# A graph network on one core: SyncE fetches some source tiles row by row, and the ring of gathered tiles is cut to 16 slots

## The chip, the cores and the metric

The kernel runs on one core of a Trainium2 chip. The metric is the device time of one execution in microseconds (us). A core has TensorE (PE in the profile; its weight loads are PEld), VectorE (DVE), ScalarE (ACT), GpSimd (POOL) and SyncE (SP). SyncE computes nothing: it waits on semaphores and starts DMA transfers. GpSimd starts the indirect DMAs, which fetch rows by a list of indices.

## What is computed

A graph has 6250 nodes with 256 features each and 100,000 edges sorted by destination. Three layers run one after the other, and a layer needs the nodes' rows that the layer before it wrote:

```python
ew = edge_attr @ edge_w + edge_b
for l in range(3):
    residual = x
    msg = relu(x[src] * ew)
    out = 0
    for i in range(3):                                  # edge types
        h = segment_sum(msg * rel_masks[i][:, None], dst, n) * inv_cnt[i][:, None]
        out = out + h @ weights[l, i]
    out = out + x @ roots[l] + biases[l]
    x = residual + relu(out)
result = layernorm(x_in + x)
```

## The kernel before

The edges are cut into 782 tiles of 128, and two tiles are a pair, so each layer has 391 pairs (`NP`). A loop over steps q runs on every engine, written out in full, and the engines meet through semaphores alone. For pair q the work is this.

- POOL (`gather`, L692 to L702) issues one indirect DMA per tile. It fetches 128 rows `x[src]` of 1 KB each into a slot of the ring `xg`, which has XR = 20 slots, so ten pairs. Before it, L695 waits until the pair that used the slot XR tiles earlier has been collected (`s_sc`). POOL does nothing else in the three layers: it runs through the 2346 tiles in order, as fast as it can and as the slots come free. The first twelve tiles of the second and third layers are read from a copy (`others`), which lacks the last block of nodes; from tile twelve on POOL waits for the last store of the layer before (`s_xo`, L718).
- PE makes the edge weights `ew` of the pair (L867) from `at`, a transposed attribute tile, which in layers 1 and 2 SP reloads from DRAM two groups of two pairs ahead (`reload_attr`, L574).
- DVE waits for both gathers (`s_g`, L1298) and multiplies `xg` by `ew` (L1300). ACT applies the ReLU (L791). PE adds up the messages by destination and type with selector matrices (L911, `collect`), which frees the slots. DVE adds the result to the sums (L1138).
- Every six or more steps a block of 128 nodes is finished: `turn_x`, `mix` (L961), a few DVE operations, and SP stores the block (`store`, L594 and L597) and loads the next blocks (`load_x`, L580; `load_x0`, L586 in layer 2).

SP's program (L617 to L663) goes through the same steps in order. In layer 0 an even step has `load_attr` (L562, four groups ahead) and `keep_attr` (L568); in layers 1 and 2 it has `reload_attr`. The block loads and stores lie between. Every wait on SP holds back all that follows it on SP.

DVE, which needs node numbers as addresses, loads four of them into registers with one instruction every second step (L1274) and works out an address from one of them for each tile (a register operation at L1138).

Of the kernel before, what the change touches and what calls it, by code (L numbers as in the profile page):

```python
# [62 lines left out]
def gnn_program(nc, x_in, src, dst, edge_attr, edge_type, weights, roots, biases, edge_w, edge_b,  # L63
# [8 lines left out]
    NT = 782  # L72
    LAST = E - 128 * (NT - 1)
    NP = NT // 2
# [5 lines left out]
    NB = 49  # L80
    NLAST = N - 128 * (NB - 1)
    NG = NQ = 196
    XR, SR, TR, AR = 20, 8, 3, 6
    XB, XT, TB = 4, 2, 4
    PAD = 1000000
    BR = 196
# [10 lines left out]
    xs = [x_in, x1, x2, out]  # L97
    others = [None, y1, y2]
    AHEAD = 6

    order, _, _, blocks, starts, first = plan()

# [13 lines left out]
    with ctx:  # L116
# [13 lines left out]
        lo = sb("lo", [128, NT])  # L130
        hb = sb("hb", [128, NT], BF16)
        xg = sb("xg", [128, XR, D])
        S = sb("S", [128, SR, WK])
        at = sb("at", [128, TR, 512], F32R)
        hs = sb("hs", [128, 3, 4, 64])
# [71 lines left out]
        s_z0 = sem("s_z0")  # L207
        s_flag = sem("s_flag")
        s_g = sems("s_g", XR)
        s_e, s_m, s_r, s_S, s_sc, s_acc = (sem(n) for n in ("s_e", "s_m", "s_r", "s_S", "s_sc", "s_acc"))  # L210
        s_an = sems("s_an", 3)
        s_hi, s_lo, s_tr, s_atc = sem("s_hi"), sem("s_lo"), sem("s_tr"), sem("s_atc")
# [38 lines left out]
        def attrs(g):  # L251

            return 16 * (g // 3 + 1) + (16 if g % 3 == short % 3 and g >= short else 0)

        def starting(q, lag):

# [287 lines left out]
        def _(eng):  # L544
# [60 lines left out]
            load_attr(2)  # L605
            eng.dma_start(idx[:, 0:2], src_t[:, 0:2]).then_inc(s_src, 16)

            def load_sources(l):
                for k in hosts_k:
                    eng.wait_ge(s_d1, NB * l + k + 1)  # L610
                for j in range(2 * AHEAD):
                    a = 128 * tile(j)
                    n = min(128, E - a)
                    eng.dma_start(hot(j)[:, 0:n].bitcast(I32), src[a:a + n].rearrange("(q p) -> q p", q=1)
                                  .broadcast_to([128, n])).then_inc(s_br0, 16)

            def fast():  # L617
                for l in range(L):
                    late = (13, 9, 15)[l]
                    for q in range(-4, end):  # L620
                        if l == 0 and q % 2 == 0:
                            if 3 <= q // 2 + 4 < NG:
                                load_attr(q // 2 + 4)
                            if 0 <= q // 2 < NG:
                                keep_attr(q // 2)
                        if l and q % 2 == 0 and TR <= q // 2 + 2 < NG:
                            reload_attr(l, q // 2 + 2)
                        if l < L - 1 and q == NP:
                            for i in range(0 if l else TR):
                                eng.wait_ge(s_ao[i], 16 * uses(1, i, TR, NG))  # L630
                            for g in range(TR):
                                reload_attr(l + 1, g)
                        if q == 0:
                            for i in range(TB if l else 0):
                                eng.wait_ge(s_xo[i], 16 * uses(l, i, TB, NB))
                            for k in range(XB if l else 0):
                                load_x(l, k)
                            if l == L - 1:
                                load_x0(0)
                                load_x0(1)  # L640
                        if l == 0 and q in (1, 3, 5, 7):
                            load_x(l, q // 2)
                        if l == 0 and q in (2, 4, 6, 8, 10):
                            load_weights(l, q // 2 - 1)
                        if l == 0 and q == 20:
                            eng.wait_ge(s_zc, 1)
                            for y in (y1, y2):
                                eng.dma_start(y[N - 128:N - 127, :].rearrange("a (p c) -> (a p) c", c=2),
                                              zcol[:, :]).then_inc(s_zr, 16)
                        if q == 8 and l:  # L650
                            eng.wait_ge(s_rd, NB * l)
                            for i in range(R + 2):
                                load_weights(l, i)
                        if q == 370 and l < L - 1:
                            load_sources(l)
                        for k in starting(q, 8 if l else 12):
                            if k + XB < NB:
                                load_x(l, k + XB)
                        for k in starting(q, 9):
                            if l == L - 1 and k + 2 < NB:  # L660
                                load_x0(k + 2)
                        for k in starting(q, late):
                            store(l, k)  # L663

            both(eng, "sync", fast)
            for i in range(TB):
# [4 lines left out]
        def _(eng):  # L671
# [18 lines left out]
                                  base=b, pattern=[[-1, 128]], channel_multiplier=1).then_inc(s_df, 1)  # L690

            def gather(l, j):  # L692
                n = l * NT + j
                if n >= XR:
                    eng.wait_ge(s_sc, 2 * ((n - XR) // 2 + 1))  # L695
                if l and j < 2 * AHEAD:
                    rows_in, rows_at = others[l], idx2[:, 1, j:j + 1]
                else:
                    rows_in, rows_at = xs[l], idx[:, tile(j):tile(j) + 1]
                eng.indirect_dma_start(  # L700
                    out=xg[:, n % XR, :], out_offset=None, in_=rows_in,
                    in_offset=bass.IndirectOffsetOnAxis(ap=rows_at, axis=0)).then_inc(s_g[n % XR], 16)  # L702

            eng.wait_ge(s_src0, 32)
            for j in range(2 * AHEAD):
# [3 lines left out]
            def fast():  # L709
                for l in range(L):  # L710
                    if l:
                        eng.wait_ge(s_zr, 32)
                        eng.wait_ge(s_i2, 6)
                        for i in range(TB):
                            eng.wait_ge(s_yo[i], 16 * twice(NB * l, i))
                        for j in range(2 * AHEAD):
                            gather(l, j)
                        for i in range(TB):  # L718
                            eng.wait_ge(s_xo[i], 16 * uses(l, i, TB, NB))
                    for j in range(2 * AHEAD, NT):  # L720
                        gather(l, j)

            both(eng, "gpsimd", fast)

# [2 lines left out]
        def _(eng):  # L727
# [49 lines left out]
            def fast():  # L777
                for l in range(L):
                    for q in range(-6, end):
                        Q = l * NP + q  # L780
                        if q == NP - 1:
                            eng.wait_ge(s_m1, l + 1)
                            v = xg[:, (2 * Q) % XR, :]
                            eng.activation(v, v, ACT.Relu).then_inc(s_r1, 1)
                            eng.wait_ge(s_m, Q + 1)
                            v = xg[:, (2 * Q + 1) % XR, :]
                            eng.activation(v, v, ACT.Relu).then_inc(s_r, 1)
                        elif 0 <= q < NP:
                            eng.wait_ge(s_m, Q + 1)
                            v = xg[:, (2 * Q) % XR:(2 * Q) % XR + 2, :]  # L790
                            eng.activation(v, v, ACT.Relu).then_inc(s_r, 1)  # L791
                        if l == 0 and q % 2 == 0 and 1 <= (q + 2) // 2 < NG:
                            attr_copy((q + 2) // 2)
# [43 lines left out]
        def _(eng):  # L837
# [50 lines left out]
            def collect(l, q):  # L888
# [16 lines left out]
                for i in range(2):  # L905
# [3 lines left out]
                        eng.wait_ge(s_acc, 2 * V)  # L909
                    for h in range(2):  # L910
                        last = eng.matmul(sums_bank(l, q, i)[:, 192 * i + 96 * h:192 * i + 96 * h + 96],  # L911
                                          xg[:, n % XR, 128 * h:128 * h + 128], S[:, slot(l, 2 * q + i), :],
                                          start=True, stop=True)
                    last.then_inc(s_sc, 1)

# [84 lines left out]
        def _(eng):  # L1000
# [119 lines left out]
                                  ALU.is_equal).then_inc(s_hot, 1)  # L1120

            def first_rows(l, q):
                v = xg[:, (2 * (l * NP + q)) % XR:(2 * (l * NP + q)) % XR + 2, :]
                n = AHEAD * (l - 1) + q + 1
                eng.wait_ge(s_fx, n)
                eng.tensor_tensor(v, v, pD[q % 2][:, :].rearrange("p (i d) -> p i d", i=2), ALU.add).then_inc(s_fa, 1)
                eng.wait_ge(s_fa, n)
# [138 lines left out]
            def fast():  # L1266
                for l in range(L):
                    todo = {}
                    for q in range(-6, end):
# [14 lines left out]
                        if q == NP - 1:  # L1284
                            eng.wait_ge(s_e, Q + 1)
                            for i in range(2):
                                n = 2 * Q + i
                                eng.wait_ge(s_g[n % XR], 16 * (n // XR + 1))
                                v = xg[:, n % XR, :]
                                eng.tensor_tensor(v, v, pE[Q % 2][:, 256 * i:256 * i + 256],  # L1290
                                                  ALU.mult).then_inc(s_m if i else s_m1, 1)
                        elif 0 <= q < NP:
                            for i in range(2):
                                n = 2 * Q + i
                                eng.wait_ge(s_g[n % XR], 16 * (n // XR + 1))
                            if l and q < AHEAD:
                                first_rows(l, q)
                            eng.wait_ge(s_e, Q + 1)  # L1298
                            v = xg[:, (2 * Q) % XR:(2 * Q) % XR + 2, :]
                            eng.tensor_tensor(v, v, pE[Q % 2][:, :].rearrange("p (i d) -> p i d", i=2),  # L1300
                                              ALU.mult).then_inc(s_m, 1)
                        if q == 2 and l:
# [94 lines left out]
```

## Time and profile before

| | us |
|---|---|
| median of 3 runs | 2966.34 (2965.96 to 2968.15) |
| the profiled execution | 2967.96 |
| its span, first to last instruction | 2966.2 |
| busy: PE, DVE, POOL, ACT | 2606.5, 2139.6, 2234.6, 1279.8 |
| mean granted TensorE clock | 0.968 of full speed |

The profile is of one execution. It lists groups of instructions with their busy time, mean duration and the idle time before them, with what ended that idle time. Queues that compute nothing (SP) have no busy time: there the durations of the DMA instructions and the waits are read. "Issue" as the end of an idle time means that nothing the profile shows was waited for.

### The profile page before, as it was taken

The page shows a single profiled execution, that of the slowest core. Times are in us where ns is not written, and L with a number is a line of the kernel's source. Part 1 is how long each engine was busy: PE and PEld are TensorE (multiplying, and loading weights), DVE is VectorE, ACT ScalarE, POOL GpSimd, SP SyncE. Part 2 cuts the span into 40 slices and gives each one's busy share as a digit, 9 for nine tenths or more (in the row PEclk, how much of TensorE's full clock was granted, in tenths as well). Part 3 has the DMA queues.
Part 4 walks back from the last instruction along what each step waited for, and adds up shares of the span by engine and source line. Part 5 has one row for each costly group of instructions (what it writes and reads, how often), then busy time and mean ns, then how long its engine had stood idle before and what let it go on. Part 6 is the DMA issues. An engine that isn't in the chain of part 4 may idle for free.

```text
span 2966.2 us, 59909 instructions
## 1 busy us (share of the span) xinstructions
PE 2606.5 (88%) x18436; PEld 2398.4 (81%) x18436; DVE 2139.6 (72%) x6028; ACT 1279.8 (43%) x2738; POOL 2234.6 (75%) x2364
## 2 busy tenths in 40 slices
PE   7999999999999888888888888888888888888887
PEld 6988888988899777778787787778877787788776
DVE  6877777877778766666666666677767767777776
ACT  6767776777666422233333333223223223333232
POOL 7777777777777777777777777777777777777776
PEclk9999999999999999999999999999899999999999
DMA  7665666666666545555555555555555555555554
GB/s 175 164 167 161 167 167 165 167 168 166 166 167 175 170 147 153 148 153 152 154 153 152 152 153 151 163 155 155 150 148 153 153 153 153 153 154 150 154 151 120
DMA packets 334989, 465.42 MB, mean 157 GB/s; under 512 B 158995, under 2 KB 221646, under 8 KB 334670
## 3 DMA queue, kind: packets, MB, share of 16 engines
q0 software_dynamic: 112608, 307.65, 36.8%
q1 hardware_dynamic: 221244, 153.70, 17.8%
q8 instruction: 156, 2.56, 0.3%
q14 instruction: 163, 1.34, 0.1%
q10 hardware_dynamic: 818, 0.18, 0.0%
HBM read 403.94 MB, written 57.36 MB: 156 GB/s over the span
## 4 chain that ended last, share of the span: by engine, by line
PE 46%; DMA 19%; POOL 16%; issue 12%; DVE 5%; ACT 1%; DVEq 0%; ACTq 0%; POOLq 0%
PE bank L911 22%; POOL xg L700 16%; DMA xg<-x,idx 14%; PE bank L961 10%; PE bank L867 10%; DMA xg<-in_x_dram,idx 5%; DVE xg L1300 2%; PE bank L846 2%; DVE acc L1138 2%; ACT at L753 1%; PE bank L936 1%; DVE t L1155 1%; PE bank L903 1%; DMA at<-attr_t 0%; PE bank L884 0%
## 5 line engine op out<-in xcount | busy, mean ns | idle before, releaser
L700 POOL DMA_INDIRECT xg<-x,idx x1540 | 1464.0, 951 | 469.5 <-issue 331.4
L791 ACT ACTIVATE xg<-xg 128x512 f32<-128x512 f32 x1170 | 737.5, 630 | 1642.8 <-DVE xg L1300 1636.7
L911 PE MATMUL bank<-S,xg 128*128 128x96 f32 x9384 | 1322.4, 286 | 138.3 <-DVE acc L1138 102.0
L911 PEld LDWEIGHTS bank<-S,xg 128*128 128x128 f32 x9384 | 1183.2, 197 | 215.8 <-ACT xg L791 181.1
L1300 DVE TENSOR_TENSOR xg<-xg,bank 128x512 f32<-128x512 f32 x1170 | 802.7, 686 | 742.6 <-issue 341.5
L867 PE MATMUL bank<-wsb,at 128*128 128x256 f32 x4692 | 911.3, 317 | 152.5 <-DVE xg L1300 126.1
L700 POOL DMA_INDIRECT xg<-in_x_dram,idx x782 | 745.4, 953 | 238.7 <-issue 173.2
L867 PEld LDWEIGHTS bank<-wsb,at 128*128 128x128 f32 x4692 | 684.2, 196 | 234.6 <-DVE xg L1300 90.4
L1138 DVE TENSOR_TENSOR acc<-acc,bank 128x192 f32 x2346 | 812.9, 347 | 37.2 <-PE bank L911 18.7
L961 PE MATMUL bank<-W,acc 128*128 128x256 f32 (+1 forms) x1764 | 491.6, 402 | 0.8 <-DVE acc L1138 0.7
L961 PEld LDWEIGHTS bank<-W,acc 128*128 128x128 f32 (+1 forms) x1764 | 378.0, 254 | 1.3 <-DVE acc L1138 1.1
L1097 DVE TENSOR_TENSOR S<-bank,kr 128x384 f32<-128x384 f32 x588 | 322.9, 549 | 0.7 <-issue 0.7
L812 ACT ACTIVATE oh_a<-iota,lo 128x128 bf16<-128x128 bf16 x782 | 266.1, 388 | 0.0
L1155 DVE SCALAR_TENSOR_TENSOR t<-bank,inv,t 128x256 f32<-128x256 f32 (+1 forms) x441 | 209.0, 474 | 11.7 <-PE bank L961 11.3
L961 PE MATMUL bank<-W,xT 128*128 128x256 f32 (+1 forms) x588 | 165.8, 407 | 0.0
L846 PE MATMUL bank<-ident,hs 128*64 128x128 f32 x782 | 121.9, 280 | 24.3 <-ACT xT L799 14.0
L961 PEld LDWEIGHTS bank<-W,xT 128*128 128x128 f32 (+1 forms) x588 | 108.8, 203 | 9.9
L753 ACT ACTIVATE at<-bank 64x512 fp32r<-64x512 f32 x196 | 112.6, 574 | 9.1 <-PE bank L846 9.1
L846 PEld LDWEIGHTS bank<-ident,hs 128*64 128x64 f32 x782 | 86.7, 121 | 29.3 <-DVE hs L1012 17.2
L903 PE MATMUL bank<-oh_b,oh_a 128*128 128x12 bf16 x782 | 80.2, 174 | 8.8 <-issue 7.9
L763 ACT ACTIVATE acc<-zcol 128x768 f32<-128x768 f32 (+1 forms) x98 | 81.2, 831 | 10.8 <-PE bank L961 10.8
L936 PE MATMUL bank<-ident,xblk 128*128 128x128 f32 (+1 forms) x294 | 59.5, 286 | 24.2 <-ACT at L753 24.1
(75 smaller groups left out, 749.7 us busy)
## 6 DMA issues: line engine op xcount, KB each, us to landing
at<-attr_t SPq DMA_DIRECT2D x390, 128.0 KB
attr_t<-at SPq DMA_DIRECT2D x195, 128.0 KB
xg<-x,idx POOLq DMA_INDIRECT x1540
xg<-in_x_dram,idx POOLq DMA_INDIRECT x782
hs<-in_edge_attr_dram SPq DMA_DIRECT2D x194, 64.0 KB
x<-t SPq DMA_DIRECT2D x96, 128.0 KB
xblk<-x SPq DMA_DIRECT2D x96, 128.0 KB
y<-t SPq DMA_DIRECT2D x94, 128.0 KB
```

The source lines that it names most:

```text
L700: eng.indirect_dma_start(out=xg[:, n % XR, :], out_offset=None, in_=rows_in, in_offset=bass.IndirectOffsetOnAxis(ap=rows_at, axis=0)).then ...
L753: eng.activation(at[0:64, g % TR, 0:w], pT[0:64, 0:w], ACT.Copy).then_inc(s_atc, 1)
L791: eng.activation(v, v, ACT.Relu).then_inc(s_r, 1)
L812: eng.activation(oh_a[:, j % AR, :], iota[:, 1:129], ACT.Sign, bias=lo[:, tile(j):tile(j) + 1]).then_inc(s_oh, 1)
L846: last = eng.transpose(pT[0:64, 128 * i:128 * i + 128], hs[:, g % 3, i, :], ident[:, :])
L867: last = eng.matmul(pE[Q % 2][:, 256 * i:256 * i + 256], at[:, sl, c:c + 128], wsb[:, p, :], start=(p == 0), stop=(p == 1))
L911: last = eng.matmul(sums_bank(l, q, i)[:, 192 * i + 96 * h:192 * i + 96 * h + 96], xg[:, n % XR, 128 * h:128 * h + 128], S[:, slot(l, 2 * ...
L961: last = eng.matmul(o, a, W[:, 2 * (r % 4) + h, :], start=(h == 0), stop=(h == 1))
L1097: eng.tensor_tensor(S[:, at4:at4 + w, :], steps_of[:, 1:WK + 1].unsqueeze(1).to_broadcast([128, w, WK]), kr[:, c:c + w].unsqueeze(2).to_br ...
L1138: eng.tensor_tensor(a, a, sums_bank(l, q, i)[:, 192 * i:192 * i + 192] .rearrange("p (h w) -> p h w", h=2), ALU.add).then_inc(s_acc, 1)
L1155: return eng.scalar_tensor_tensor(tt, products(k, m), inv[0:n, 3 * blocks[k] + r:3 * blocks[k] + r + 1], tt, ALU.mult, ALU.add)
L1300: eng.tensor_tensor(v, v, pE[Q % 2][:, :].rearrange("p (i d) -> p i d", i=2), ALU.mult).then_inc(s_m, 1)
```

## The change

SP takes over part of the gathering. In layer 0 five of the 391 pairs (92, 165, 238, 311, 384), in layers 1 and 2 six each (72, 134, 197, 259, 321, 384) are left out of POOL's list. SP fetches their rows with one plain DMA per row: 256 DMAs per pair, 4352 in all. For eight rows at a time SP loads eight node numbers from SBUF (`rown`) into registers. The rows of a pair are spread over the steps before its use (from step 12 in layer 0, from step 2 in the others), and the last is asked for eight steps (`LEAD`) before the step that uses the pair. They land in a buffer `xr` of two pairs of their own. The four slots of `xr` come out of the ring, which goes from 20 to 16 slots. The ring's places are counted over the pairs that are left, so POOL goes on in order without gaps. DVE, ACT and PE take their operands from `xr` for those pairs; DVE then waits once, for 256 increments of 16. At step 0 SP also loads the node numbers of the ten distinct pairs, with one DMA each.

```diff
-    XR, SR, TR, AR = 20, 8, 3, 6
+    XR, SR, TR, AR = 16, 8, 3, 6
+    LEAD = 8
+    def spread(n, begin):
+        return [begin + (NP - 7 - LEAD - begin) * (i + 1) // n + LEAD for i in range(n)]
+    sync_from = [12, 2, 2]
+    by_sync = [spread(n, a) for n, a in zip((5, 6, 6), sync_from)]
...
+        xr = sb("xr", [128, 2 * 2, D])
+        rown = sb("rown", [128, 128], I32)
...
+            def load_row_numbers():
+                for i, p in enumerate(pairs):
+                    a = 128 * tile(2 * p)
+                    eng.dma_start(rown[2 * i:2 * i + 2, :], src[a:a + 256].rearrange("(q p) -> q p", q=2)).then_inc(s_rn, 16)
+            def fetch_rows(l, q):
+                a, n = sync_from[l], len(by_sync[l])
+                todo = [min(256 * n, max(0, 256 * n * (p - a) // (NP - 7 - LEAD - a))) for p in (q, q + 1)]
+                for r in range(*todo):
+                    i, m = divmod(r, 256)
+                    u = sync_pair(l, i)
+                    p = 2 * pairs.index(by_sync[l][i]) + m // 128
+                    if u == 0 and m == 0:
+                        eng.wait_ge(s_rn, 16 * len(pairs))
+                    if u >= 2 and m == 0:
+                        eng.wait_ge(s_sc, collected_pair(u - 2))
+                    if m % 8 == 0:
+                        _, vals = nc.values_load_multi_w_load_instructions(
+                            rown[p:p + 1, m % 128:m % 128 + 8], engines=[mybir.EngineType.SP], min_val=0, max_val=N - 1,
+                            skip_runtime_bounds_check_because="a source is a node's number")
+                        numbers.update({m + j: v for j, v in enumerate(vals)})
+                    eng.dma_start(xr[m % 128:m % 128 + 1, 2 * (u % 2) + m // 128, :],
+                                  xs[l][bass.ds(numbers.pop(m), 1), :]).then_inc(s_row[l][u % 2], 16)
...
+                        if l == 0 and q == 0:
+                            load_row_numbers()
...
                         for k in starting(q, late):
                             store(l, k)
+                        fetch_rows(l, q)
...
             def gather(l, j):
-                n = l * NT + j
-                if n >= XR:
-                    eng.wait_ge(s_sc, 2 * ((n - XR) // 2 + 1))
+                G = ring_place[l * NP + j // 2]
+                c = 2 * G + j % 2
+                if c >= XR:
+                    eng.wait_ge(s_sc, 2 * (in_ring[G - XR // 2] + 1))
...
                     for j in range(2 * AHEAD, NT):
-                        gather(l, j)
+                        if j // 2 not in by_row[l]:
+                            gather(l, j)
```

## Rows read from the trace of the kernel before

**Rows 1.** Groups on POOL: form xcount | busy us, mean ns | idle before, ended by.

```profile
L700 POOL DMA_INDIRECT xg<-x,idx x1540 | 1464.0, 951 | 469.5 <-issue 331.4 <-PE bank L911 138.1
L700 POOL DMA_INDIRECT xg<-in_x_dram,idx x782 | 745.4, 953 | 238.7 <-issue 173.2 <-PE bank L911 64.6 <-DMA idx<-in_src_t_dram 0.5
L700 POOL DMA_INDIRECT xg<-y,idx x24 | 22.7, 948 | 7.3 <-issue 5.8 <-PE bank L911 1.5
```

**Rows 2.** Waits: who, for whom: us in total, times, longest us.

```profile
POOL xg L700 <- issue: 510.4, 1674, 0.3
DVE xg L1300 <- DMA xg<-x,idx: 279.5, 304, 3.5
POOL xg L700 <- PE bank L911: 204.2, 670, 0.3
```

**Rows 3.** Timeline of POOL, its start, the second layer, its end: start, duration (us).

```profile
4.30 1.10 POOL L700 DMA_INDIRECT xg<-in_x_dram,idx  x1 [0.53 <-DMA idx<-in_src_t_dram]
...
1003.14 0.95 POOL L700 DMA_INDIRECT xg<-x,idx  x1 [0.30 <-issue]
...
2950.40 0.95 POOL L700 DMA_INDIRECT xg<-x,idx  x1 [0.30 <-issue]
```

**Rows 4.** Three stretches, one per layer: length, busy us (x instructions), clock, DMA.

```profile
47.00:950.00 903.00, 843.38 (x6694) 796.60 (x6692) 698.64 (x2311) 628.64 (x1570) 683.78 (x720) 0.98 0.61 165
1005.00:1935.00 930.00, 807.98 (x5336) 729.46 (x5335) 632.20 (x1546) 283.64 (x469) 704.11 (x742) 0.97 0.52 154
1988.00:2918.00 930.00, 797.89 (x5327) 730.73 (x5327) 666.38 (x1772) 281.80 (x515) 704.27 (x741) 0.96 0.52 152
```

**Rows 5.** Waits of SP's queue in the stretch of layer 0 (47 to 950 us).

```profile
SPq L562 <- PE bank L846: 629.1, 178, 8.5
SPq L568 <- ACT at L753: 13.2, 25, 1.3
```

**Rows 6.** The same in the stretch of layer 1 (1005 to 1935 us).

```profile
SPq L574 <- PE bank L867: 592.2, 143, 7.2
SPq L580 <- DVE t L1194: 178.0, 45, 5.3
```

**Rows 7.** The same in the stretch of layer 2 (1988 to 2918 us).

```profile
SPq L574 <- PE bank L867: 386.4, 124, 8.0
SPq L580 <- DVE t L1194: 139.7, 44, 5.4
SPq L594 <- ACT t L774: 136.4, 23, 7.8
SPq L586 <- DVE t L1199: 122.9, 46, 6.0
```

**Rows 8.** DMA instructions by line: duration ns min/median/max, first and last start.

```profile
L614 SPq DMA_DIRECT2D acc<-in_src_dram x24: 432/432/520, 941.3 to 1921.3; - x24
L580 SPq DMA_DIRECT2D xblk<-x x98: 265/338/449, 1000.6 to 2887.7; - x98
L580 SPq DMA_DIRECT2D xblk<-in_x_dram x45: 583/584/1607, 82.3 to 936.8; - x45
L733 ACTq DMA_DIRECT2D acc<-in_L_gnn_edge_b_dram x1: 537/537/537, 2.7 to 2.7; - x1
```

**Rows 9.** Timeline of SP: the short last block (106 rows) of layer 0 is stored.

```profile
1047.14 0.29 SPq L594 DMA_DIRECT2D x<-t  x1
1047.47 0.37 SPq L597 DMA_DIRECT2D y<-t  x1
```

**Rows 10.** Register instructions on DVE by line, as in Rows 8.

```profile
L1274 DVEq TENSOR_LOAD <-brow x588: 339/560/1221, 15.0 to 2952.0; - x196
L1138 DVEq FUSED_REGOPS  x2346: 46/46/46, 20.6 to 2956.3; - x196
```

**Rows 11.** Timeline of PE and POOL early in layer 2 (pair 4's collect, tile 24).

```profile
1995.55 1.33 PE L911 MATMUL bank<-S,xg 128*128 128x96 f32 x8
...
1999.40 0.95 POOL L700 DMA_INDIRECT xg<-x,idx  x1 [0.30 <-issue]
```

**Rows 12.** Timeline of SP: the last store of layer 0.

```profile
997.92 0.34 SPq L594 DMA_DIRECT2D x<-t  x1
```

More of the change, by code:

```diff
@@ L209, in gnn_program @@
         s_g = sems("s_g", XR)
+        s_rn = sem("s_rn")
+        s_row = [sems(f"s_row{l}_", 2) for l in range(L)]
         s_e, s_m, s_r, s_S, s_sc, s_acc = (sem(n) for n in ("s_e", "s_m", "s_r", "s_S", "s_sc", "s_acc"))
@@ L253, in attrs, with sync_pair, rows_of, tile_rows @@
             return 16 * (g // 3 + 1) + (16 if g % 3 == short % 3 and g >= short else 0)
+        by_row = [sorted(by_sync[l]) for l in range(L)]
+        in_ring = [l * NP + q for l in range(L) for q in range(NP) if q not in by_row[l]]
+        ring_place = {Q: i for i, Q in enumerate(in_ring)}
+        assert all(AHEAD <= p < NP - 1 and p // 2 != short for p in sum(by_row, []))
+        assert all(len(set(p)) == len(p) for p in by_row)
+        def sync_pair(l, i):
+            return sum(len(p) for p in by_sync[:l]) + i
+        def rows_of(Q):
+            l, q = divmod(Q, NP)
+            if q in by_sync[l]:
+                c = 2 * (sync_pair(l, by_sync[l].index(q)) % 2)
+                return xr[:, c:c + 2, :]
+            c = 2 * ring_place[Q] % XR
+            return xg[:, c:c + 2, :]
+        def tile_rows(n):
+            return rows_of(n // 2)[:, n % 2, :]
+        def wait_rows(eng, n):
+            l, q = divmod(n // 2, NP)
+            if q in by_sync[l]:
+                i = by_sync[l].index(q)
+                eng.wait_ge(s_row[l][sync_pair(l, i) % 2], 16 * 256 * (i // 2 + 1))
+            else:
+                c = 2 * ring_place[n // 2] + n % 2
+                eng.wait_ge(s_g[c % XR], 16 * (c // XR + 1))
         def starting(q, lag):
@@ L606, in _, with collected_pair @@
             eng.dma_start(idx[:, 0:2], src_t[:, 0:2]).then_inc(s_src, 16)
+            pairs = sorted(set(sum(by_row, [])))
+            def load_row_numbers():
+                for i, p in enumerate(pairs):
+                    a = 128 * tile(2 * p)
+                    eng.dma_start(rown[2 * i:2 * i + 2, :], src[a:a + 256].rearrange("(q p) -> q p", q=2)).then_inc(s_rn, 16)
+            numbers = {}
+            def fetch_rows(l, q):
[16 more added lines that the diff above has]
+                                  xs[l][bass.ds(numbers.pop(m), 1), :]).then_inc(s_row[l][u % 2], 16)
+            def collected_pair(u):
+                l = max(k for k in range(L) if sync_pair(k, 0) <= u)
+                return 2 * (l * NP + by_sync[l][u - sync_pair(l, 0)] + 1)
             def load_sources(l):
@@ L700, in gather @@
                 eng.indirect_dma_start(
-                    out=xg[:, n % XR, :], out_offset=None, in_=rows_in,
-                    in_offset=bass.IndirectOffsetOnAxis(ap=rows_at, axis=0)).then_inc(s_g[n % XR], 16)
+                    out=xg[:, c % XR, :], out_offset=None, in_=rows_in,
+                    in_offset=bass.IndirectOffsetOnAxis(ap=rows_at, axis=0)).then_inc(s_g[c % XR], 16)
             eng.wait_ge(s_src0, 32)
@@ L782, in fast @@
                             eng.wait_ge(s_m1, l + 1)
-                            v = xg[:, (2 * Q) % XR, :]
+                            v = tile_rows(2 * Q)
                             eng.activation(v, v, ACT.Relu).then_inc(s_r1, 1)
                             eng.wait_ge(s_m, Q + 1)
-                            v = xg[:, (2 * Q + 1) % XR, :]
+                            v = tile_rows(2 * Q + 1)
                             eng.activation(v, v, ACT.Relu).then_inc(s_r, 1)
@@ L789, in fast @@
                             eng.wait_ge(s_m, Q + 1)
-                            v = xg[:, (2 * Q) % XR:(2 * Q) % XR + 2, :]
+                            v = rows_of(Q)
                             eng.activation(v, v, ACT.Relu).then_inc(s_r, 1)
@@ L911, in collect @@
                         last = eng.matmul(sums_bank(l, q, i)[:, 192 * i + 96 * h:192 * i + 96 * h + 96],
-                                          xg[:, n % XR, 128 * h:128 * h + 128], S[:, slot(l, 2 * q + i), :],
+                                          tile_rows(n)[:, 128 * h:128 * h + 128], S[:, slot(l, 2 * q + i), :],
                                           start=True, stop=True)
@@ L1122, in first_rows @@
             def first_rows(l, q):
-                v = xg[:, (2 * (l * NP + q)) % XR:(2 * (l * NP + q)) % XR + 2, :]
+                v = rows_of(l * NP + q)
                 n = AHEAD * (l - 1) + q + 1
@@ L1286, in fast @@
                             for i in range(2):
-                                n = 2 * Q + i
-                                eng.wait_ge(s_g[n % XR], 16 * (n // XR + 1))
-                                v = xg[:, n % XR, :]
+                                wait_rows(eng, 2 * Q + i)
+                                v = tile_rows(2 * Q + i)
                                 eng.tensor_tensor(v, v, pE[Q % 2][:, 256 * i:256 * i + 256],
@@ L1292, in fast @@
                         elif 0 <= q < NP:
-                            for i in range(2):
-                                n = 2 * Q + i
-                                eng.wait_ge(s_g[n % XR], 16 * (n // XR + 1))
+                            for i in range(1 if q in by_row[l] else 2):
+                                wait_rows(eng, 2 * Q + i)
                             if l and q < AHEAD:
@@ L1298, in fast @@
                             eng.wait_ge(s_e, Q + 1)
-                            v = xg[:, (2 * Q) % XR:(2 * Q) % XR + 2, :]
+                            v = rows_of(Q)
                             eng.tensor_tensor(v, v, pE[Q % 2][:, :].rearrange("p (i d) -> p i d", i=2),
```

## The prediction

> **What bounds the kernel now.** I read the groups on POOL first, because the change takes work from POOL. The three groups of gathers hold 1464.0 + 745.4 + 22.7 us of busy time and 469.5 + 238.7 + 7.3 us of idle time [rows 1]: 2947.6 us for 2346 gathers, 1.256 us each. The reader is to see that this idle time is no waiting. In the list of waits its longest piece is 0.3 us, the same whether "issue" or a collect on PE is named as its end [rows 2], so 0.30 us is what POOL spends between two gathers anyway, and the ring never held it up. The timeline says the same: from the first gather at 4.30 us to the last at 2950.40 there are 2345 periods of 1.2564 us with no gap at the changes of layer [rows 3]. POOL runs for 2947 of the 2966.2 us and sets the end. The others follow: DVE sits waiting for a gather to land 304 times in two layers [rows 2], and PE, the next busiest, is busy 843 of 903 us in layer 0 and 808 and 798 of 930 us in the others [rows 4], where two gathers (one pair) take 2.51 us.
>
> **Taken from POOL.** 17 pairs, 34 gathers, at 1.2564 us: 42.7 us, all of it on the path that sets the end. The waits in front of POOL's other gathers are as many as before, so I change nothing in their period.
>
> **Put on SP: how much room.** SP has no busy time, but its waits are its room. In the stretch of layer 0 it waits 629.1 + 13.2 = 642 us of 903 [rows 5], in layer 1 592.2 + 178.0 = 770 of 930 [rows 6], in layer 2 386.4 + 139.7 + 136.4 + 122.9 = 785 [rows 7]. The stretches cover nearly all steps in which rows are fetched: 903 / 2.513 = 359 steps of 1280 / 364 = 3.52 rows, 1263 rows; 930 / 2.513 = 370 steps of 1536 / 374 = 4.11 rows, 1520 rows. A pace 1.45% quicker takes 13 us of room from each. So a row may cost SP (642 - 13) / 1263 = 0.498 us, (770 - 13) / 1520 = 0.498 us and (785 - 13) / 1520 = 0.508 us. In layer 0 there is one more charge. A block load right behind the attribute store takes 0.584 us there, against 0.338 us in the other layers [rows 8]; if whatever comes behind that store pays this 0.25 us, it falls on a row about 180 times, 45 us, and the room shrinks to (629 - 45) / 1263 = 0.463 us. SP is being filled to the brim, and the whole case hangs on what a row costs.
>
> **What a row costs SP.** It is one DMA instruction, one register operation and an eighth of a register load. No row DMA with an address from a register is in the trace. The nearest rows:
> - 128-row transfers one behind another (L614) take 0.432 us; a block load of layers 1 and 2, mostly behind an idle spell, takes 0.338 [rows 8].
> - The transfers of the short block, 106 rows, are cheaper: 0.265 us is the least of a load [rows 8], 0.29 and 0.37 us behind another [rows 9].
> - One transfer of a single row exists, the bias of the edge weights, issued by ACT among its first DMAs: 0.537 us [rows 8].
> - Gaps between DMA instructions are 0.04 us [rows 9]. A register operation takes 0.046 us and a load of four numbers 0.56 us at the median, 0.339 at the least [rows 10]. With a gap of 0.045 each, that is 0.09 us a row and, for one load per eight rows, (0.56 + 0.045) / 8 = 0.076 us; two loads of four would make it 0.15.
>
> Ends: 0.265 + 0.04 + 0.09 + 0.05 = 0.445 us, and 0.537 + 0.04 + 0.09 + 0.15 = 0.82 us; with 0.432 it is 0.64. I take the 106-row load at 0.265, because the step from 128 to 106 rows lowers the price by 0.07 to 0.14 us and one row lies beyond it on that side, while the 0.537 us stands in the first 5 us, where SP's own transfers are dear too. That gives 0.265 + 0.04 + 0.09 + 0.076 = 0.47 us; I work with 0.475. Layer 0 then lacks 0.012 x 1280 = 15 us, of which the lead of the loads swallows some (below); the other two layers have room.
>
> Against taking the cheap end speaks a rule of the Trainium skill, "DMA: Bandwidth & Descriptors", section "Rules for kernel authors": many small transfers are to be joined into a large one, since below 64 KB one pays mostly overhead. The trace agrees in so far as the one single row took no less than a tile, 0.537 us [rows 8]; by that the cost is 0.75 us and the time far over 3500. The same page, section "Why a DMA increments its semaphore by 16 and not by 1", adds that a transfer on fewer than 16 DMA engines makes the issuing queue write the missing increments itself; the 106-row transfers, cheaper in spite of it, do not bear out a surcharge.
>
> **What stands behind SP.** Everything SP issues later queues behind the rows: the attribute loads, block loads and stores. A reload for group g is issued when PE is at pair 2g - 5 and used at pair 2g, about five steps or 12.5 us on; with 4 us left for the landing (an estimate), SP may lag by about 8 us before PE waits. The longest waits that let SP run ahead are of 7 to 8.5 us [rows 5 to 7]. A shortfall up to 8 us in a layer costs nothing; more goes to the end in full, since rows and loads of the following steps are then late as well. The last row of a pair has eight steps, 20 us. Layer 0's shortfall costs 15 - 8 = 7 us by this; as an estimate I enter 3, because the 45 us above are themselves an upper bound of that charge.
>
> **The smaller ring.** Were the ring short by two pairs, POOL would wait for the collect of pair p - 8 in place of p - 10. The tightest place that I found is early in layer 2: tile 24's gather starts at 1999.40, and the pair it would then wait for, pair 4, is collected at 1995.55 + 1.33 = 1996.88 [rows 11]. 2.5 us are left at the worst; elsewhere the followers are one or two pairs behind. I cost the ring at nothing; if that cover goes, a few us per change of layer.
>
> **Ends of layers and the start.** Pair 384 gives the followers one pair more than POOL in the last seven, about 2 us of backlog, part of it still there at the end. The last store of layer 0 is issued at 997.92 [rows 12] and POOL's first gather that needs it starts at 1003.14 [rows 3]; 5.2 us that the landing has to fit in, so little is lost. The ten loads of node numbers at step 0 hold SP up by 10 x 0.47 = 4.7 us once, when the loads lead by several steps. Together I enter 2 us, bounds 0 and 8. Fewer operations on DVE (one wait for two) are worth nothing.
>
> **Sum.** Against the profiled execution: 2967.96 - 42.7 + 3 + 2 = 2930 us. The median of the runs lies 1.6 us lower: 2966.3 - 42.7 + 5 = 2929 us. The forecast's own range is 2919 (a period on POOL a shade shorter, no losses) to 2948.
>
> **The rivals.**
> - *SyncE becomes the bound (slower).* If a row costs c, the shortfalls are 1280 (c - 0.463) + 1536 (c - 0.498) + 1536 (c - 0.508), less three times 8 us of lead, against a gain of 42.7. They cancel at c = 0.507 us. From there each 0.01 us costs 43 us: 0.52 gives 2966 + 58 = 3024, 0.54 gives 3110, 0.64 over 3500. For it speak the 0.432 us of back-to-back transfers and the 0.537 us of the single row; against it the 0.29 us of the 106 rows, with which c is 0.50. Signs in the profile: SP hardly waits, DVE waits for row DMAs, PE for the attribute loads, and POOL for collects by microseconds.
> - *No change.* The same mechanism at c from 0.505 to 0.509: the shortfall eats the gain, about 2966.
> - *PE takes over in layer 0.* Its 843 us in 359 steps are 2.35 us a step, and the new pace is 2.476. If its short waits grow with the pace, the 12.6 us of the five pairs of layer 0 are lost: 2929 + 10 = 2939. Against it: 5% is still free, and the ring lets the followers fall behind and recover.
>
> **How the numbers follow.** The forecast, c below about 0.49, has 0.50; PE in layer 0 has 0.12; the cancelling case, with other losses of that size, 0.08; SyncE as the bound 0.30. Predicted is the forecast's 2929 us. The range runs from 2919 to 3050: it leaves out the slower half of the slow case. A measurement of this kernel can tell about 0.2% from no change, 6 us. Faster: 0.62, same 0.08, slower 0.30.
>
> **What would show it.** Right: POOL's gathers number 2312 at 1.256 us, with idle pieces still of 0.30 us; SP's row DMA lasts 0.26 to 0.30 us and eight rows with their load below 3.9 us; SP still has waits in each layer, fewest in layer 0. Wrong: a row DMA of 0.35 us or more, or a second register load, puts c past 0.51; then the step that failed is the price of a row. If rows cost less and POOL waits for collects by more than 0.3 us, it is the ring or the followers.

## The result: slower, SyncE sets the pace

The changed kernel takes 3127.85 us (median of 8 runs, 3121.82 to 3133.67) against 2967.79 us for the kernel before on the same chips (8 runs): a ratio of 1.0541, 95% interval 1.053 to 1.0552. The forecast was 2929 us, the range went to 3050. What happened is the rival in which SyncE becomes the bound.

The groups on POOL in the changed kernel, which answer to [rows 1] (L782 is the gather):

```profile
L782 POOL DMA_INDIRECT xg<-x,idx x1516 | 1435.3, 947 | 593.4 <-issue 333.1 <-PE bank L994 260.1 <-DMA y<-t 0.3
L782 POOL DMA_INDIRECT xg<-in_x_dram,idx x772 | 734.5, 951 | 300.7 <-issue 151.3 <-PE bank L994 149.1 <-DVE flag L1140 0.3
L782 POOL DMA_INDIRECT xg<-y,idx x24 | 22.7, 946 | 13.3 <-PE bank L994 8.5 <-issue 4.9
```

POOL did lose its 34 gathers (2312 are left) and a gather takes what it took. But the idle time before them has grown from 716 to 907 us, and the waits, answering to [rows 2], say for whom (who, for whom: us in total, times, longest):

```profile
POOL xg L782 <- issue: 489.3, 1597, 1.6
POOL xg L782 <- PE bank L994: 417.6, 713, 6.5
PEld bank L950 <- DMA at<-attr_t: 407.4, 228, 8.9
DVE xg L1381 <- PE bank L950: 355.9, 288, 8.4
PE bank L950 <- DMA at<-attr_t: 351.0, 202, 8.7
ACT hs L828 <- DMA hs<-in_edge_attr_dram: 270.2, 158, 7.0
```

POOL now waits up to 6.5 us for a collect (0.3 before). PE waits for the attribute tiles that SP reloads (8.7 us at the longest), in layer 0 ACT for the attributes that SP loads. DVE's wait for the gathers, 279.5 us in layers 1 and 2 before [rows 2], is not among the long ones any more: the tiles are there, the edge weights are not. The attribute tiles and the attributes that PE and ACT wait for are both loaded by SP.

SP's queue, its waits in the stretch of the rows of layer 0 (40 to 1040 us), which answer to [rows 5]:

```profile
SPq L613 <- ACT at L836: 20.2, 41, 3.2
SPq L607 <- PE bank L929: 10.6, 16, 2.5
SPq L674 <- PE bank L994: 2.3, 3, 0.8
```

33 us of waits are left of 642: SP is full. Its own instructions (min/median/max ns, first and last start; the lines for the rows of layer 0, of layer 1, of layer 2, and the register load):

```profile
L678 SPq FUSED_REGOPS  x1280: 37/37/48, 44.2 to 1024.8; - x183
L678 SPq MOVE xr<-in_x_dram x1280: 29/29/38, 44.3 to 1024.9; - x183
L678 SPq DMA_DIRECT2D xr<-in_x_dram x1280: 224/228/775, 44.4 to 1024.9; - x183
...
L678 SPq DMA_DIRECT2D xr<-x x1536: 224/228/418, 1064.1 to 2061.6; - x192
...
L678 SPq DMA_DIRECT2D xr<-x x1536: 224/228/337, 2098.8 to 3087.1; - x192
...
L674 SPq TENSOR_LOAD <-rown x544: 697/796/3240, 42.9 to 3083.2; - x182
```

The DMA of a row is cheap, 0.228 us. But each has a register operation and a MOVE in front of it, and a load of eight numbers takes 0.796 us. How they follow each other is seen in the chain of waits (start, duration, what), from 1503 to 1508 us:

```profile
1503.08 0.42 SPq L619
1503.49 0.05 issue
1503.68 0.28 SPq L678
1503.96 0.04 issue
1504.15 0.23 SPq L678
1504.37 0.04 issue
1504.55 0.23 SPq L678
...
1506.45 0.79 SPq L674
1507.40 0.26 SPq L678
1507.66 0.05 issue
1507.71 0.45 SPq L619
```

A row every 0.41 us (1504.15, 1504.55): 0.23 of DMA, 0.04 behind it, 0.14 for the register operation, the MOVE and their gaps, which the chain leaves out. With an eighth of the load, 0.82 / 8 = 0.10, that is 0.51 us undisturbed; a row behind another transfer or behind a load takes 0.26 to 0.28 instead of 0.23. Over a layer it is more: the rows of layer 0 take 980.5 us from the first to the last; SP's other work there was 903 - 642 = 261 us in 359 steps, so 265 in the 364 steps, and 33 us are waits: (980.5 - 265 - 33) / 1280 = 0.53 us a row, 0.56 if the waits are not taken off. The same for layers 1 and 2 with 997.5 and 988.3 us gives 0.53 to 0.55 and 0.52 to 0.55. Counted in the trace from the end of each instruction on SP to the end of the next, waits left out, a row takes 0.54 us in layer 0 and 0.53 in the others: 0.27 for the DMA, 0.15 for the register operation and the MOVE, 0.11 to 0.12 for its share of the load. The room was 0.498 to 0.508.

The stretches in which rows are fetched, with the granted clock of TensorE, answering to [rows 4]:

```profile
47.00:1020.00 973.00, 858.11 (x6751) 810.76 (x6750) 709.77 (x2335) 631.78 (x1583) 688.32 (x725) 0.97 0.58 156
1070.00:2060.00 990.00, 806.61 (x5308) 764.56 (x5307) 646.87 (x1540) 287.51 (x468) 696.12 (x737) 0.90 0.50 145
2105.00:3087.00 982.00, 809.15 (x5334) 765.86 (x5333) 686.19 (x1778) 285.57 (x517) 698.20 (x738) 0.90 0.50 146
```

### The profile page after: what moved, and what is told of

Read it like the earlier page. It is cut to its first block, busy times and chain, and to the rows that moved or that the text cites. A ratio compares the mean times of both kernels' runs of the same rounds, so it can differ in the third digit from the quotient of the medians.

```text
span 3123.2 us, 73485 instructions
## 1 busy us (share of the span) xinstructions
PE 2619.9 (84%) x18436; PEld 2474.1 (79%) x18436; DVE 2178.6 (70%) x6028; ACT 1285.0 (41%) x2738; POOL 2195.0 (70%) x2330
## 4 chain that ended last, share of the span: by engine, by line
SPq 46%; PE 24%; issue 14%; DMA 11%; ACT 3%; DVE 2%; DVEq 0%; ACTq 0%; POOL 0%
SPq L678 26%; PE bank L994 10%; SPq L674 9%; DMA at<-attr_t 7%; PE bank L950 7%; PE bank L1044 6%; SPq L619 3%; DMA hs<-in_edge_attr_dram 3%; SPq L625 2%; SPq L613 2%; SPq L639 1%; SPq L642 1%; SPq L607 1%; PE bank L929 1%; ACT oh_a L895 1%
## 5 line engine op out<-in xcount | busy, mean ns | idle before, releaser
L782 POOL DMA_INDIRECT xg<-x,idx x1516 | 1435.3, 947 | 593.4 <-issue 333.1
L874 ACT ACTIVATE xg<-xg 128x512 f32<-128x512 f32 x1153 | 723.1, 627 | 1477.0 <-DVE xg L1381 1469.8
L950 PE MATMUL bank<-wsb,at 128*128 128x256 f32 x4692 | 961.2, 330 | 367.3 <-DMA at<-attr_t 351.0
L994 PEld LDWEIGHTS bank<-S,xg 128*128 128x128 f32 x9248 | 1225.4, 206 | 10.5 <-ACT xg L874 6.1
L1381 DVE TENSOR_TENSOR xg<-xg,bank 128x512 f32<-128x512 f32 x1153 | 788.6, 684 | 431.9 <-PE bank L950 355.9
L950 PEld LDWEIGHTS bank<-wsb,at 128*128 128x128 f32 x4692 | 722.9, 206 | 448.3 <-DMA at<-attr_t 407.4
L782 POOL DMA_INDIRECT xg<-in_x_dram,idx x772 | 734.5, 951 | 300.7 <-issue 151.3
L1044 PE MATMUL bank<-W,xT 128*128 128x256 f32 (+1 forms) x588 | 193.5, 461 | 0.0
L1095 DVE TENSOR_TENSOR hs<-hs 128x128 f32<-128x128 f32 x196 | 57.5, 294 | 188.3 <-ACT hs L828 187.9
L828 ACT ACTIVATE hs<-hs 128x128 fp32r<-128x128 f32 x196 | 60.2, 308 | 270.5 <-DMA hs<-in_edge_attr_dram 270.2
L1044 PEld LDWEIGHTS bank<-W,xT 128*128 128x128 f32 (+1 forms) x588 | 126.2, 235 | 14.5
```

The source lines that it names most:

```text
L782: eng.indirect_dma_start(out=xg[:, c % XR, :], out_offset=None, in_=rows_in, in_offset=bass.IndirectOffsetOnAxis(ap=rows_at, axis=0)).then ...
L950: last = eng.matmul(pE[Q % 2][:, 256 * i:256 * i + 256], at[:, sl, c:c + 128], wsb[:, p, :], start=(p == 0), stop=(p == 1))
L1044: last = eng.matmul(o, a, W[:, 2 * (r % 4) + h, :], start=(h == 0), stop=(h == 1))
```

## The experiments

Two theories to begin with. A: SP's total per layer (rows and its own work) is longer than the steps take, and everything else waits for it. B: the cost is the smaller ring, the lateness of the rows, or the row transfers themselves. Each run is set against runs of the kernel before that were taken with it. The medians of these lie between 2960 and 2968 us, so where two experiments are compared, the ratios count.

**The ring alone.**

```diff
-    XR, SR, TR, AR = 20, 8, 3, 6      # in the kernel before
+    XR, SR, TR, AR = 16, 8, 3, 6
```

> The kernel before with a ring of 16 slots, nothing else changed; POOL gathers all tiles. Theory A (SyncE has no room for its rows: in the changed kernel it waits 139 us in all, against 2340 before): the ring does not matter, 2966 us within 6, POOL's idle pieces stay at 0.30 us. Theory B (the smaller ring is what costs: POOL waits 418 us for collects in the changed kernel): tens of us or more over 2966.

Measured: 2960.01 against 2959.95 us, ratio 1.000 (0.999 to 1.001). POOL's waits in that kernel:

```profile
POOL xg L700 <- issue: 505.7, 1660, 0.3
POOL xg L700 <- PE bank L911: 208.4, 684, 0.3
```

No piece is longer than 0.3 us. The ring of 16 slots costs nothing, as the prediction had it; the 6.5 us in the changed kernel come from late collects.

**Fewer rows.**

```diff
-    by_sync = [spread(n, a) for n, a in zip((5, 6, 6), sync_from)]
+    by_sync = [spread(n, a) for n, a in zip((4, 5, 5), sync_from)]
```

> The changed kernel with four pairs fetched row by row in layer 0 and five in each of the others, 3584 rows in place of 4352. In the changed kernel a row costs SyncE 0.55 us in layer 0 and 0.54 in the others, gaps and the eighth of a load included. Theory A: SyncE then needs 1024 x 0.55 + 262 = 825 us of the 900 of layer 0 and 1280 x 0.54 + 160 = 850 of 925 in the others, so it keeps pace, and 28 gathers less give 2966 - 35 + 3 = 2934 us. Theory B (the ring, or rows that land too late, or the row transfers slowing the gathers): it stays slower than 2966, by about 14/17 of 158 us, 3096.

Measured: 2925.43 against 2959.95 us, ratio 0.9884 (0.9868 to 0.9901). 34.5 us less, where 28 gathers are 35.2 us. The mechanism works as soon as SP has room. The rows of the three layers:

```profile
L678 SPq DMA_DIRECT2D xr<-in_x_dram x1024: 224/228/402, 45.2 to 951.6; - x171
...
L678 SPq DMA_DIRECT2D xr<-x x1280: 224/226/427, 991.9 to 1912.8; - x183
...
L678 SPq DMA_DIRECT2D xr<-x x1280: 224/228/302, 1959.0 to 2875.9; - x183
```

They last 906, 921 and 917 us: the pace of POOL, against 980, 998 and 988 in the changed kernel.

**All row DMAs, from fixed addresses.** The register load goes, and the source is a constant.

```diff
-                    if m % 8 == 0:
-                        _, vals = nc.values_load_multi_w_load_instructions(...)
-                        numbers.update(...)
                     eng.dma_start(xr[m % 128:m % 128 + 1, 2 * (u % 2) + m // 128, :],
-                                  xs[l][bass.ds(numbers.pop(m), 1), :]).then_inc(s_row[l][u % 2], 16)
+                                  xs[l][m:m + 1, :]).then_inc(s_row[l][u % 2], 16)
```

> The changed kernel with all its row DMAs, but from fixed addresses (rows 0 to 255 in place of the sources; so 34 tiles hold other rows than asked for): no register load, no register operation, no move. Theory A: a row costs 0.24 + 0.05 = 0.29 us, SyncE has room, 2966 - 43 + 3 = 2926 us. Theory B: the 4352 transfers, the ring and the lead are as in the changed kernel, about 3125 us.

Measured: 2921.87 against 2959.95 us, ratio 0.9871 (0.9851 to 0.9891), 38 us less. The 4352 transfers, the ring, the lead and the two-pair buffer are all as in the changed kernel. What is gone is the register work, and with it the whole loss; that the sources are also fixed rows instead of scattered ones is put aside by the next run. SP's timeline in that kernel (start, duration):

```profile
1402.17 0.45 SPq L619 DMA_DIRECT2D at<-attr_t  x1
1402.66 2.46 SPq L673 DMA_DIRECT2D xr<-x  x8
1405.17 0.45 SPq L619 DMA_DIRECT2D at<-attr_t  x1
```

Eight rows in 2.46 us, 0.31 each, with no MOVE.

**Byte offsets.** VectorE multiplies the node numbers by 1024 once, so the register holds the offset and the operation per row falls away; all outputs are as before.

```diff
+                        if l == 0 and q == 8:
+                            n_rows = 2 * len(set(sum(by_row, [])))
+                            eng.wait_ge(s_rn, 8 * n_rows)
+                            eng.tensor_scalar(rown[0:n_rows, :], rown[0:n_rows, :], 10, None,
+                                              ALU.logical_shift_left).then_inc(s_rs, 1)
...
-                        eng.wait_ge(s_rn, 16 * len(pairs))
+                        eng.wait_ge(s_rs, 1)
...
-                    eng.dma_start(xr[m % 128:m % 128 + 1, 2 * (u % 2) + m // 128, :],
-                                  xs[l][bass.ds(numbers.pop(m), 1), :]).then_inc(s_row[l][u % 2], 16)
+                    eng.dma_start(xr[m % 128:m % 128 + 1, 2 * (u % 2) + m // 128, :].bitcast(U8),
+                                  xs[l].rearrange("n d -> (n d)").bitcast(U8)[bass.ds(numbers.pop(m), 1024)]
+                                  .rearrange("(q p) -> q p", q=1)).then_inc(s_row[l][u % 2], 16)
```

> The changed kernel with node numbers multiplied by 1024 once on VectorE, so that a loaded register is the byte offset itself and the register operation of each row goes. Theory A: a row costs 0.54 - 0.04 - 0.04 = 0.46 us (0.48 in layer 0); SyncE needs 1280 x 0.48 + 262 = 876 of 900 us and 1536 x 0.46 + 160 = 867 of 925, it just keeps pace: 2926 to 2945 us. Theory B: nothing changes at the ring or the landing, about 3125 us.

Measured: 2920.85 against 2959.95 us, ratio 0.9866 (0.9849 to 0.9882). One register operation of 0.037 us and its gap, per row, is the difference between 5.4% slower and 1.3% faster; the rows come from the same scattered addresses as in the changed kernel. The rows of the three layers, and POOL's waits:

```profile
L680 SPq DMA_DIRECT2D xr<-in_x_dram x1280: 227/228/899, 44.7 to 951.1; - x183
...
L680 SPq DMA_DIRECT2D xr<-x x1536: 224/228/617, 990.4 to 1911.0; - x192
...
L680 SPq DMA_DIRECT2D xr<-x x1536: 227/228/394, 1957.4 to 2872.3; - x192
...
POOL xg L784 <- issue: 485.3, 1591, 0.6
POOL xg L784 <- PE bank L996: 219.2, 719, 0.3
```

39.1 us of the 42.7 arrive; 906 us for the rows of layer 0 is again POOL's pace.

**Layer by layer.** The counts (4, 6, 6) and (5, 5, 5) in the line above.

> Four pairs in layer 0, six in each of the others. Theory A, with the stretches from step 12 or 2 to step 376 in the changed kernel (975, 992 and 982 us against 903, 919 and 918 in the kernel with byte offsets): only layers 1 and 2 are short of room, 73 + 64 us less some 8 at the ends of the layers; from 2923 us (16 pairs, with room) that is 3050 us. If instead the shortage were one thing over the whole kernel (4096 rows in place of 4352), about 3060 minus nothing in layer 0: its stretch would be longer than 903 us as well.

> Five pairs in every layer. Theory A: only layer 0 is short of room, 72 us less 4 at its end; from 2924 us that is 2992 us, with the stretches of layers 1 and 2 at 919 us as with four, five and five pairs.

Measured: 3054.68 us with four, six and six, ratio 1.0293 (1.0272 to 1.0313), and 3002.11 us with five in each, 1.0116 (1.0095 to 1.0136), against 2967.59 us; 3050 and 2992 were reckoned. The rows of layers 0 and 1, first for four, six and six, then for five in each:

```profile
L678 SPq DMA_DIRECT2D xr<-in_x_dram x1024: 224/228/487, 43.8 to 950.7; - x171
...
L678 SPq DMA_DIRECT2D xr<-x x1536: 224/228/393, 991.0 to 1991.3; - x192
```

```profile
L678 SPq DMA_DIRECT2D xr<-in_x_dram x1280: 224/228/476, 43.9 to 1026.2; - x183
...
L678 SPq DMA_DIRECT2D xr<-x x1280: 224/228/392, 1065.5 to 1986.3; - x183
```

With four pairs the rows of layer 0 take 907 us and with five 982; those of layer 1 take 1000 us with six pairs and 921 with five. Each layer has its own limit, between the two counts, and a layer that keeps below it loses nothing to the one that doesn't.

**More lead.**

```diff
-    LEAD = 8
+    LEAD = 16
```

> The changed kernel with the last row asked for 16 steps ahead of its use in place of eight; the rows are spread over eight steps less in each layer. Theory A: not lateness but SyncE's total; the eight steps in which SyncE now fetches nothing are lost for it, about 8 x 2.05 = 16 us per layer: 3125 + 45 = 3170 us. Theory C (rows land too late for the step that uses them, lead too short): clearly faster than 3125 us.

Measured: 3162.04 us, ratio 1.0654 (1.0633 to 1.0676). Asking earlier makes it slower, by about the steps in which SP then fetches nothing: 34 us over the changed kernel's 3128, 45 were reckoned. Lateness against the lead was not the cause.

**A load for 32 rows.**

```diff
-                    if m % 8 == 0:
+                    if m % 32 == 0:
...
-                            rown[p:p + 1, m % 128:m % 128 + 8], engines=[mybir.EngineType.SP], ...
+                            rown[p:p + 1, m % 128:m % 128 + 32], engines=[mybir.EngineType.SP], ...
```

> The changed kernel with 32 node numbers per register load in place of eight (136 loads in place of 544). From one number 0.47 us, four 0.56, eight 0.80 I reckon on 2.1 us for 32, that is 0.067 a row in place of 0.10 to 0.115: a row at 0.52 us in layer 0 and 0.50 in the others. Theory A: SyncE's need 1280 x 0.52 + 262 = 928 against 903, 1536 x 0.50 + 160 = 928 against 919: 2921 + 25 + 9 + 9 = 2964 us, within 25. If the load's price did not matter: 3125 us.

Measured: 2946.08 against 2967.59 us, ratio 0.993 (0.9913 to 0.9946). The load, and the rows of the three layers:

```profile
L674 SPq TENSOR_LOAD <-rown x136: 2030/2172/2809, 43.1 to 2885.7; - x136
...
L678 SPq DMA_DIRECT2D xr<-in_x_dram x1280: 224/228/521, 46.1 to 965.1; - x183
...
L678 SPq DMA_DIRECT2D xr<-x x1536: 224/228/558, 1005.8 to 1939.7; - x192
...
L678 SPq DMA_DIRECT2D xr<-x x1536: 224/228/314, 1981.4 to 2903.8; - x192
```

2.172 us for 32 numbers, 0.068 each, where eight cost 0.796, 0.10 each. The 0.03 us a row are enough to turn the change into a small gain, 18 us under the reckoning. But SP still sets the pace: the rows take 919, 934 and 922 us, where they take 906, 921 and 915 with byte offsets, POOL still waits up to 5.5 us for a collect, and 21.5 of the 42.7 us arrive. The kernel sits close to the limit, a little beyond it.

**Both, and more pairs.** Byte offsets and loads of 32 together, with (5, 6, 6) and with (5, 7, 7).

> Both savings on the register side together: byte offsets and 32 numbers per load (2.17 us in the run before, 0.07 a row), with the change's five, six and six pairs. A row at 0.42 us; SyncE has 60 us and more of room per layer. Theory A: 34 gathers less in full, 42.7 us, with 2 to 4 us given back at the ends of the layers: 0.986 to 0.987 of the kernel before, no better than byte offsets alone.

> The same with five, seven and seven pairs. Theory A: SyncE needs 1792 x 0.42 + 162 = 915 of some 916 us in layers 1 and 2, just full; 38 gathers less, 47.7 us, less 3 to 6 us: 0.985 of the kernel before. If a row costs 0.43 or more, the fetching stretches of layers 1 and 2 are longer than 919 us and it is no faster than with six.

Measured against 2959.83 us: 2918.69 us, ratio 0.9857 (0.9841 to 0.9874), and 2913.83 us, ratio 0.9843 (0.9826 to 0.9859). The medians are the lowest here; the intervals of the two overlap. 46.0 us of the 47.7 that 38 gathers are worth arrive with (5, 7, 7). Where SP keeps pace, POOL is the bound again and a further pair is worth its 2.5 us. With (5, 7, 7) SP is nearly full once more: while the rows of layers 1 and 2 are fetched, 20 and 31 us of waits are left to it.

## Why the prediction was wrong

- *POOL is the bound, and a pair is worth 2.51 us:* right. With SP in pace the gain is 34.5 of 35.2 us for 14 pairs, 39.1 of 42.7 for 17, 46.0 of 47.7 for 19.
- *SP's room, 0.498 and 0.508 us a row:* about right, some 0.02 too wide. The kernels with a row at 0.53 us or more lose in just the layers that fetch the larger number of rows. But with loads of 32 a row takes 0.49 us by the count in the trace, under that room, and the rows still took 13, 13 and 7.5 us longer than with byte offsets; the room is nearer to 0.48. In layer 0 I lowered it to 0.463 for a charge of 45 us behind the attribute store. The trace of the changed kernel shows less than half: behind that store a row's DMA takes 0.29 us (115 times) against 0.23 behind another row, and a register load 1.45 us (20 times) against 0.83, some 20 us together.
- *The price of a row, 0.47 us:* the step that failed. By its terms, predicted and measured: the DMA with its gap 0.305 and 0.27; the register operation 0.09 and, with a MOVE that I did not expect, 0.14; the share of the load 0.076 and 0.10; and 0.02 to 0.05 for rows behind other transfers or a load, and for the loads above their median, which I had not entered. Together 0.53 to 0.55 us. The error lay in the register work, not in the transfer, on which my argument between the ends turned: neither of the two signs that I had named for a price past 0.51 came, a row's DMA of 0.35 us or a second register load. What told was eight rows with their load, 8 x 0.41 + 0.82 = 4.1 us, above the 3.9 of my list. I had taken the load of four numbers, 0.56 us [rows 10], for one of eight. The trace of the kernel before also held SP's load of a single number, 0.468 us; a line through the two, which lie on different engines, gives 0.68 for eight, still short of the 0.80 measured.
- *What hides the shortfall, 8 us per layer:* about this size in sum, but not in each layer. Against the same pairs with byte offsets the stretches of rows grew by 74, 77 and 73 us (980.5, 997.5 and 988.3 against 906.4, 920.6 and 914.9), 224 together, and the whole span by 203 (3123.2 against 2920.2). Some 20 us came back in the steps without rows, none of it in layer 0. That the lead of the loads gave it back, as I had it, is not shown; in the chain of waits a tile lands 2.5 to 3.8 us behind its issue, where I had estimated 4.
- *The ring at nothing:* right, shown alone. *The start and the ends of layers at 2 us, with layer 0's shortfall 5:* the kernels in pace stay 0.7 to 4.6 us short of the full gain.
- *The rival:* its formula gave 3110 us at 0.54 us a row, 3128 was measured. Its condition and price held, and of its signs all but one: no wait of DVE for a row's DMA is in the trace, since the rows came in time and the attribute tiles did not. I gave it 0.30 and cut the range at 3050, although the bounds of the row's price went to 0.82 us. With a slope of 43 us for each 0.01 us, the range should have followed these bounds.
- *The rule on many small transfers* of "DMA: Bandwidth & Descriptors" in the Trainium skill, section "Rules for kernel authors", spoke against the change. The outcome went its way, but the runs show another reason: a row's DMA took SP 0.228 us, less than the 0.432 us of a tile, and without the register work 4352 of them were worth their while.

## What to carry to other kernels

When work moves to an engine that has room, and it fills that room to a few per cent, count every instruction of one unit with its gap: here DMA, register operation, MOVE and the share of a load. I had argued over the first, missed the MOVE and taken the load too small. A queue that runs full passes each hundredth of a microsecond on, times thousands; so leave slack, or cut the unit's cost (addresses worked out beforehand, larger register loads) before adding units.

## What the runs showed that I had not expected

- A register load has a price per number: on SP 0.796 us for eight and 2.172 for 32, so about 0.057 us for each further one. On DVE four took 0.56 us [rows 10].
- A DMA whose address comes from a register had a MOVE of 0.029 us in front of it; from a fixed address it had none, and its own duration was a little longer (0.31 us a row in all, against 0.27 for the DMA and its gap).
- TensorE's granted clock was 0.90 of 2.4 GHz in the mean of the stretches of layers 1 and 2 of the changed kernel, so part of the time was at the lower level of 1.2 GHz; it was 0.97 and 0.96 before [rows 4]. TensorE had about the same busy time in a longer stretch, with waits of up to 8.7 us for attribute tiles in between. In layer 0 it stayed at 0.97, and the rows took 74 us longer there as well, so that loss needs no lower clock. No run separates what the clock cost in the other two layers.
